# Stacking three 32-row score products into one 96-row product, through a DRAM scratch

### What does this kernel compute?

```python
q = (x1 @ Wq).reshape(B, N, H, hd).transpose(0, 2, 1, 3)   # B=32, N=256, H=4, hd=32
k = (x1 @ Wk).reshape(B, N, H, hd).transpose(0, 2, 1, 3)
v = (x1 @ Wv).reshape(B, N, H, hd).transpose(0, 2, 1, 3)
scores = jnp.einsum('bhnd,bhmd->bhnm', q, k) / np.sqrt(hd)
scores = jnp.where(adjacency[None, None] > 0, scores, -1e9)
attn = softmax(scores); o = einsum('bhnm,bhmd->bhnd', attn, v)
o = o @ Wo + bo
x2 = _layernorm(x1 + o, g2, be2)
```

### What was edited?

The second batch's parts of q and k are stored, head by head, in a DRAM scratch (four stores per unit) and read back into QS and KS (four loads), in which the 96 rows hold hi, hi, lo of q against hi, lo, hi of k as the slices in the diff place them. Steps 2 and 3 then do one 96-row product per head where they did three 32-row ones. ScalarE's next q copy waits for the unit's stack to be filled. QS and KS share their room with `hid` of the later MLP.

```diff
@@ -29,6 +29,8 @@
 SCALE = HD ** -0.5
 MASKED = -(2.0 ** 100)
 I, F, G, O = range(4)
+STACKED = ((0, 0), (0, 1), (1, 0))
+STACK = len(STACKED)
 
 
 LANES = 2
@@ -956,6 +958,11 @@
             nm1 = sb("nm1", [P, 2, UT], F32, ctx)
             q = [sb(f"q_{n}", [P, UW], F32R, ctx) for n in ("hi", "lo")]
             k_ = [sb(f"k_{n}", [P, UW], F32R, ctx) for n in ("hi", "lo")]
+            stack_ctx = ctx.enter_context(ExitStack())
+            QS = sb("QS", [STACK * HD, HEADS, T], F32R, stack_ctx)
+            KS = sb("KS", [STACK * HD, HEADS, T], F32R, stack_ctx)
+            stack_ctx.close()
+            hid = sb("hid", [P, 2, 2, UW], F32, ctx)
 
             V3 = sb("V3", [P, 2, 3, UT, HEADS, HD + 1], BF16, ctx)
             zero = sb("zero", [P, HD], F32, ctx)
@@ -1013,10 +1020,14 @@
             x2T_mm = count("x2T_mm")
             x2T_out = count("x2T_out")
             v_ones = sem("v_ones")
+            stacked = count("stacked", 4 * 16)
+            q_saved = count("q_saved", 2 * 16)
+            k_saved = count("k_saved", 2 * 16)
+            QD = nc.dram_tensor("QD", (2, HD, HEADS, T), F32, kind="Internal").ap()
+            KD = nc.dram_tensor("KD", (2, HD, HEADS, T), F32, kind="Internal").ap()
             PS_T, PS_O, PS_G = 4, 6, 7
 
 
-            hid = sb("hid", [P, 2, 2, UW], F32, ctx)
             y3 = sb("y3", [P, 2, UT, D], F32, ctx)
             z3 = sb("z3", [P, 2, UT, D], F32, ctx)
             res = sb("res", [P, 2, UT, D], F32, ctx)
@@ -1064,6 +1075,26 @@
                 def _(sp):
                     for s in range(2):
                         stored[s].start(sp)
+                    for c in (stacked, q_saved, k_saved):
+                        c.start(sp)
+                    for unit in range(UNITS):
+                        def save(x, D2, n, made, saved):
+                            sp.wait_ge(made.sem, made.done(unit))
+                            src = x[:, T:2 * T].bitcast(F32)
+                            sp.dma_start(D2[n].rearrange("d h c -> h d c"), src).then_inc(saved.sem, 16)
+
+                        sp.wait_ge(stacked.sem, stacked.done(unit - 1))
+                        save(q[0], QD, 0, q_hi, q_saved)
+                        save(k_[0], KD, 0, k_hi, k_saved)
+                        save(q[1], QD, 1, q_lo, q_saved)
+                        save(k_[1], KD, 1, k_lo, k_saved)
+                        sp.wait_ge(s_mm.sem, s_mm.done(unit - 1))
+                        for D2, S2, at, saved in ((QD, QS, 0, q_saved), (KD, KS, 1, k_saved)):
+                            sp.wait_ge(saved.sem, saved.done(unit))
+                            both = S2[at * HD:(at + 2) * HD].bitcast(F32)
+                            sp.dma_start(both, D2.rearrange("n d h c -> (n d) h c")).then_inc(stacked.sem, 16)
+                            again = S2[(2 - 2 * at) * HD:(3 - 2 * at) * HD].bitcast(F32)
+                            sp.dma_start(again, D2[0]).then_inc(stacked.sem, 16)
                     with sp.Fori(0, UNITS // 2) as g:
                         for s in range(2):
                             sp.wait_ge(res_made.sem, res_made.done(g * 2 + s))
@@ -1219,6 +1250,7 @@
 
                     def qkv(unit, par):
                         act.wait_ge(q_mm.sem, q_mm.done(unit))
+                        act.wait_ge(stacked.sem, stacked.done(unit - 1))
                         nc.scalar.activation(q[0][:], ps[:, 0, :], ACT.Copy, scale=SCALE).then_inc(q_hi.sem, 1)
                         act.wait_ge(k_mm.sem, k_mm.done(unit))
                         nc.scalar.activation(k_[0][:], ps[:, 1, :], ACT.Copy).then_inc(k_hi.sem, 1)
@@ -1531,7 +1563,17 @@
                         for bank in range(2):
                             nc.tensor.matmul(scores(s)[:, 2 * bank + half, :], identb[:], maskb[:, qt, :],
                                              start=True, stop=False)
-                        for n, (a, c) in enumerate(((0, 0), (0, 1), (1, 0))):
+                        if s >= 2:
+                            if s == 2 and half == 0:
+                                pe.wait_ge(stacked.sem, stacked.done(unit))
+                            for bank in range(2):
+                                j = 2 * bank + half
+                                h = head(j)
+                                last = nc.tensor.matmul(scores(s)[:, j, :], QS[:, h, (s - 2) * P:(s - 1) * P],
+                                                        KS[:, h, :], start=False, stop=True)
+                            last.then_inc((s_half if half == 0 else s_mm).sem, 1)
+                            return
+                        for n, (a, c) in enumerate(STACKED):
                             for bank in range(2):
                                 j = 2 * bank + half
                                 rows_h = slice(head(j) * HD, (head(j) + 1) * HD)
```

### What does the profiler show before the change?

One profiled execution on the slowest core, in us unless ns is written; L12 is line 12 of the kernel. 1 busy time (PEld: TensorE's weight loads), 2 busy tenths in 40 slices (PEclk: granted clock), 3 DMA queues, 4 the chain that ended last, 5 costly groups with the idle time before them and its releaser, 6 DMA issues.

```text
span 904.3 us, 19975 instructions
## 1 busy us (share of the span) xinstructions
PE 813.0 (90%) x7059; PEld 655.9 (73%) x7059; DVE 676.2 (75%) x1575; ACT 602.7 (67%) x1236; POOL 377.0 (42%) x441
## 2 busy tenths in 40 slices
PE   4999969899999989983499999999999999997993
PEld 4999957677788867763277777778787777775662
DVE  6799849977777776667167777777777777774996
ACT  1677759867566455544277777777777877765674
POOL 5378600000002230007233665656666666644776
PEclk9999989999999999997699999999999999998997
DMA  8000000000000000010000000000000000000112
GB/s 311 1 2 1 1 1 1 0 1 1 1 0 1 1 1 0 1 51 2 0 2 2 3 2 1 0 0 0 0 0 0 0 0 0 1 3 1 47 58 82
DMA packets 5814, 13.10 MB, mean 14 GB/s; under 512 B 897, under 2 KB 2049, under 8 KB 5505
## 3 DMA queue, kind: packets, MB, share of 16 engines
q1 hardware_dynamic: 5760, 12.41, 3.7%
HBM read 8.21 MB, written 4.19 MB: 14 GB/s over the span
## 4 chain that ended last, share of the span: by engine, by line
PE 14%; POOL 12%; issue 10%; DVE 8%; ACT 7%; POOLq 0%; DVEq 0%; ACTq 0%
PE ps L1565 2%; PE ps L1483 2%; PE ps L1504 2%; ACT prob L1235 2%; POOL z L1102 2%; POOL rs L1093 2%; PE ps L1538 2%; POOL X L1129 2%; POOL x L1104 2%; POOL V L1116 2%; ACT probT L1244 2%; ACT z L1216 2%; POOL V L1118 1%; DVE bn L1447 1%; DVE y L1443 1%
## 5 line engine op out<-in xcount | busy, mean ns | idle before, releaser
L687 PE MATMUL ps<-Hhi,WX 128*128 128x512 f32 (+2 forms) x460 | 153.3, 398 | 10.2 <-ACT go_l L731 5.6
L1235 ACT ACTIVATE prob<-ps,negmax 128x256 f32<-128x256 f32 x256 | 100.6, 488 | 24.1 <-DVE negmax L1361 24.0
L687 PEld LDWEIGHTS ps<-Hhi,WX 128*128 128x128 f32 x460 | 87.8, 191 | 35.4 <-ACT go_l L731 12.1
L731 ACT ACTIVATE l_room<-ps,bias 128x512 f32<-128x512 f32 (+2 forms) x98 | 66.0, 673 | 64.7 <-PE ps L687 62.6
L1369 DVE TENSOR_TENSOR probT<-ps,probT 128x512 f16<-128x512 f32 x128 | 82.4, 685 | 35.5 <-ACT probT L1244 35.5
L796 POOL TENSOR_TENSOR Hsum<-Hhi,Hlo 128x512 f32<-128x512 f32 x12 | 18.6, 1572 | 201.3 <-DVE Hlo L784 201.3
L1361 DVE TENSOR_REDUCE negmax<-ps 128x4 f32<-128x1024 f32 x64 | 78.1, 1220 | 23.2 <-PE ps L1538 22.4
L687 PE MATMUL ps<-Hlo,WX 128*128 128x512 f32 (+2 forms) x230 | 90.9, 395 | 0.0
L687 PE MATMUL ps<-hhi_l,WH 128*128 128x512 f32 (+2 forms) x256 | 75.2, 396 | 7.2 <-DVE hhi_l L782 7.2
L1565 PEld LDWEIGHTS ps<-V,probT 128*128 128x128 f16 x2560 | 70.9, 96 | 14.0 <-issue 9.1
L1565 PE MATMUL ps<-V,probT 128*128 128x33 bf16 x2560 | 76.1, 178 | 5.3 <-DVE probT L1369 4.3
(11 more groups left out here) (198 smaller groups left out, 2167.5 us busy)
## 6 DMA issues: line engine op xcount, KB each, us to landing
X<-in_x SPq DMA_DIRECT2D x8, 512.0 KB, 7.9
out<-res SPq DMA_DIRECT2D x16, 256.0 KB, 2.0
W_raw<-in_Wih SPq DMA_DIRECT2D x1, 1024.0 KB, 12.0
W_raw<-in_Whh SPq DMA_DIRECT2D x1, 1024.0 KB, 13.2
l_room<-in_rows SPq DMA_DIRECT2D x1, 576.0 KB, 3.6
adjT<-in_adjT SPq DMA_DIRECT2D x1, 256.0 KB, 2.8
adj_sb<-in_adj SPq DMA_DIRECT2D x1, 256.0 KB, 4.3
l_room<-in_W SPq DMA_DIRECT2D x2, 128.0 KB, 3.3
```

What stands on the lines that cost most here:

```text
L687: return nc.tensor.matmul(ps[:, 4 * L + g, 0:N], W[:, w, p - 1, g * P:(g + 1) * P], v, start=start, stop=stop)
L731: a = nc.scalar.activation(buf[dst[g]][:, L, 0:N], ps[:, 4 * L + g, 0:N], ACT.Tanh if g == G else ACT.Sigmoid, bias=bias[:, 4 * (p - 1) + ...
L1235: last = nc.scalar.activation(prob[:, s % 2, h, :], scores(s)[:, h, :], ACT.Exp, bias=negmax[:, s % 2, h:h + 1])
```

### What were the times without the change?

| what | value |
|---|---|
| median time | 904.77 us |
| profiled execution | 906.09 us, its span 904.3 us |
| TensorE / VectorE / ScalarE / GpSimd busy, whole span | 90% / 75% / 67% / 42% |
| attention stage, 478 to 800 us of the span: TensorE busy | 317.1 of 322 us |
| the same stretch: VectorE, ScalarE, GpSimd busy | 250.7, 252.4, 190.1 us |
| the same stretch: granted TensorE clock, mean DMA traffic | 1.00, 1 GB/s |
| score products k_hi*q_hi (L1538), mean of one | 381 ns, 256 of them |
| mask products (L1532), mean of one | 273 ns, 256 of them |

### What was predicted before the run?

The prediction took the chain through VectorE, GpSimd and ScalarE to the y addition to bound each attention unit, so saved TensorE work gains only 2 to 3 us in all, less about 1 us possibly lost: 902.5 us, range 897 to 909.

### Did it help?

Slower: a run takes 2.1% more time than it did.

The change made the kernel slower: 923.28 us against 904.5 us run beside it, a ratio of 1.021 with a 95% interval of 1.0172 to 1.0247. The predicted range ended at 909.

The account below looks back on a forecast made before the run.

Parts of the forecast that it names:

- The saved matmul work turns into waits: Attention units: of 1.7 us TensorE work saved per unit, nearly all becomes waits; gain 0.1 to 0.2 us, 2 to 3 in all.
- The transfers stay off the path: Attention units, k_lo to scores: two queued transfers in series take 5 to 7 us, landing before the scores need them.
- The strongest rival: Attention units: eight short-row transfers queue, land 1 us late per unit, 16 us in all, 920 us; slower by over 0.5%: 0.14.
- The first unit may lose about 1 us: First attention unit: it has less slack for the transfers and may lose about 1 us.

### Why was the prediction wrong?

The main cause of the slowdown: the four stores of each unit ran together on about a quarter of the DMA engines, so the last of them landed 6.15 us after its issue. The stack was therefore full 2.2 us after TensorE could have used it, and in eight of the fourteen units measured that wait was followed by a fall of TensorE's clock to half. With the stores laid out over 128 rows, the loads cut into six to match and the rest of the change kept, a store landed in 1.8 us, the profiled execution had 0.6 us of such waits in all and no fall, and the kernel took 903.44 us beside 907.34 for the one before, instead of 923.28 beside 904.5.

1. *The saved matmul work turns into waits; a unit ends 0.1 to 0.2 us earlier.* The mechanism was right. Four halves with two stacked products each do save what was said: from a half's mask products at 561.00 to the next work at 561.46 it is 0.46 us after the change, against 0.86 before, 1.6 us per unit. With the stacked products free of charge (stack filled once, later units computing with unit 0's q and k) the kernel took 904.68 us beside 905.57, the unit period was 23.19 us as before, and the waits for the probabilities' low part, o's copy and the y addition took 24.1 us over fourteen units. The size was off: 0.00 us per unit and not 0.1 to 0.2. The y addition ended at 606.88 in that run and the weighting began at 607.11. These 0.23 us are the same as the 0.24 us between them before (582.76 to 583.00), so the gap was already a hand-over between engines and held no slack.

2. *The transfers stay off the path: a store of 256 KB landed in 2.0 us, so two transfers in series, queued with others, take 5 to 7 us, and the scores need them over 7.6 us after k_lo is ready.* This is the step that failed, by a mis-sized term. The room was even larger, 9.0 us, but it was 11.5 us from k_lo's end to TensorE's start, 6.15 of it the last store and 4.12 the last load. The price was taken from a transfer of another layout: the store of the results has 128 rows on both sides, while this store's outermost dimension on the DRAM side is the four heads. The trace shows about four sixteenths of the engines busy (share 0.24 to 0.27, up to 95 GB/s) for 6 us. With the stores laid out over 128 rows the same way took 6.5 us, from k_lo's end at 565.30 to about 571.8, inside the 5 to 7 that were predicted. The Trainium skill, page "DMA: Bandwidth & Descriptors", section "Why a DMA increments its semaphore by 16 and not by 1", says that a transfer issued from SyncE is split over the largest number of engines up to 16 that divides the slowest dimension of both sides. By that rule this store gets four engines and the one over 128 rows sixteen, and the measured 0.27 and 0.79 of DMA share and the 6.15 and 1.8 us agree.

3. *If the transfers are late, it costs 1 us per unit, 920 us.* The strongest rival named the right way to lose and nearly the right time, but for another reason and with too little chance. Its lateness was 2.2 us and not 1, of which the saved products paid back most. With the wait filled by other matmuls the kernel took 912.25 us beside 905.57, 6.7 us more. The rest of the 18.8 us of the change went with the clock. This is a second term that the prediction left at nothing: no line of it had the clock in it, as the stage had a granted clock of 1.00 before, and it was not asked what a new gap would do to it. The Trainium skill, page "TensorE: Matmul & The Clock Gate", section "What's actually happening", says that the throttled state is the default and that activity releases it. The trace agrees: 0.50 of the clock at the end of a 2.4 us wait, and the full clock again some 6 us of dense work later, or some 3 us in six of the eight units.

4. *The first unit may lose about 1 us.* It had its wait of 2.3 us like the others, and from its q copy to the next unit's took 23.55 us against 22.79 before, 0.8 us more, about as said. What the prediction left out is the last one: TensorE waits 4.25 us there, probably because no next unit's work stands between q and the stacked scores; no run tested this.

Traffic as such was rightly left out of the sum: with all transfers made and none needed, the kernel took 906.74 us beside 905.57.

### What carries over to other kernels?

Price a new transfer by its own shape: look at the outermost dimension of both sides, and take a duration only from a row whose transfer is laid out alike. Here a DMA share that stayed at a quarter while transfers were late was the sign that they were spread over few engines, and changing which dimension comes first removed the wait even with two transfers more. Before crediting an engine with saved work, follow the chain of the other engines between the two points where the work lies: here 1.6 us of TensorE's work per unit were worth nothing. And where a change can open a gap in a dense stream of matmuls, price the clock after the gap too, since here it cost nearly twice the gap's own remainder.

### What did the runs show of the hardware?

- A 128 KB store of 128 rows of 1 KB, one of four issued 0.4 to 0.6 us apart, landed in 1.7 to 1.8 us with 128 rows as the outermost dimension in DRAM. With four heads outermost the last of four landed in 6.15 us. The DMA share was 0.79 and 0.27 meanwhile.
- Waits of 1.8 to 2.9 us in an otherwise full stream of matmuls were followed by the half clock in eight of fourteen units and not in the other six. It fell after waits of 2.02, 2.03 and 2.16 us, and not after others of 2.15, 2.16, 2.18 and 2.23 us, so the wait's length alone does not tell which. What does was not settled. The half clock lasted some 3 us in six of the eight and some 6 us in two, and nothing here shows why.
- 57 GB/s of DMA traffic, in bursts of up to 332 GB/s (571 to 572 us of the version with the transfers alone), had no visible effect on the stage: the unit period with it was 23.19 us as without.
- A 96-row fp32r product of 256 columns goes at the pace of a 32-row one: two mask and two stacked products took 0.46 us from start to the next work, 0.115 us each, against 0.86 / 8 = 0.108 before. Two 32-row products on different rows, standing next to each other, did not overlap at that pace.
